# Fused attention and expert layer on eight cores: order of the second tile's input statistics, transposes and first rope

### Which function is being tuned?

```python
x = x + _layernorm(_L0_attn_ref(_layernorm(x), Wq, bq, Wkv, bkv, Wo, bo))   # x: (2, 2048, 512)
x = x + _layernorm(_L0_ffn_ref(_layernorm(x), gate_w, wd, bd, wu, bu, ws_d, bs_d, ws_u, bs_u))

# _L0_attn_ref: 16 query heads, 4 key/value heads, head size 32
q = (x @ Wq + bq); kv = (x @ Wkv + bkv)
q, k = apply_rope(q, pos), apply_rope(k, pos)        # x * cos + rotate_half(x) * sin
# chunks of 128 queries: the 16 first keys (meta) and a causal window of 128 keys
scores = einsum('bhqd,bhkd->bhqk', q_c, k_c) * scale
y = softmax(where(allowed, scores, -inf)) @ v_c
return y @ Wo + bo
# _L0_ffn_ref: 8 experts, the top 2 of them weighted, one shared expert
```

### What was edited?

Three orders change, and no instruction is added or removed. On DVE, the statistics of set 3 stand ahead of the first low part, its shift behind the first low part, its low part ahead of the rope of key part 0. On PE, the transposes of set 3 stand inside the product of key part 0, ahead of its third pass, instead of behind it. The rope of the second tile's first queries (`rope_first_queries(1)`, four operations on DVE) stands behind the maxima of chunk 2 instead of behind those of chunk 0.

```diff
@@ def turns():
-    uses = [(("xT", 0), "t0"), (("xT", 1), "t1"), (("xT", 2), "t2"), (("k", 0), "s0"), (("xT", 3), "s2"),
+    uses = [(("xT", 0), "t0"), (("xT", 1), "t1"), (("xT", 2), "t2"), (("xT", 3), "s2"), (("k", 0), "s0"),
             (("q_first", 0), "y"), (("q", 1), "t0")]
@@ TensorE
             def x_transposes(n):
+                turn_rows(n, take("xT", n))
+
+            def turn_rows(n, bank):
                 pe.wait_ge(xn_ready[n], 1)
-                bank, rows = take("xT", n), rows_of(n)
+                rows = rows_of(n)
                 for c in range(KC):
                     last = nc.tensor.transpose(bank[:, c * rows:(c + 1) * rows], xn_rows(n)[:, c * P:(c + 1) * P], ident[0:rows, 0:rows])
                 last.then_inc(t_full, 1)

-            def projection(use, m, cols, newest):
+            def projection(use, m, cols, newest, turned=None):
...
                 for c in range(KC):
                     nc.tensor.matmul(bank[:, 0:n], w_lo[:, m, c, :], xT_hi[:, c, cols], start=False, stop=False)
+                if use == ("k", 0):
+                    turn_rows(3, turned)
                 wait_emptied(pe, ("xT", newest))
                 for c in range(KC):
                     last = nc.tensor.matmul(bank[:, 0:n], w_hi[:, m, c, :], xT_lo[:, c, cols], start=False, stop=(c == KC - 1))
                 last.then_inc(t_full, 1)

             def keys(part):
-                projection(("k", part), K_PART, K_COLS[part], K_SETS[part])
+                turned = None if part else take("xT", 3)
+                projection(("k", part), K_PART, K_COLS[part], K_SETS[part], turned)
...
             keys(0)
-            x_transposes(3)
             queries(0)
             queries(1)
@@ VectorE
             normalise_in(META_SET)
+            variance_in(3)
             xT_low(0)
-            variance_in(3)
+            shift_in_of(3)
             xT_low(1)
-            shift_in_of(3)
             xT_low(META_SET)
+            xT_low(3)
             rope_in_bank(("k", 0), K_PART, kT[:, K_COLS[0]], K_COLS[0], k_roped[0])
-            xT_low(3)
             rope_first_queries(0)
...
                 maxima(c)
                 if c == 0:
                     rope_in_bank(("k", 1), K_PART, kT[:, K_COLS[1]], K_COLS[1], k_roped[1])
+                if c == 2:
                     rope_first_queries(1)
                 if c in (1, 2):
                     variance_in(c + 3)
```

### Where does the old version spend its time?

How to read it: one execution, slowest core, us unless ns; L and a number is a source line. 1 busy time by engine, 2 the same in 40 slices (tenths; PEclk the granted TensorE clock), 3 DMA queues, 4 the chain that set the end, 5 groups by cost and what they waited for, 6 DMA issues and landing times.

```text
span 157.2 us, 3194 instructions; the slowest of 8 cores (154.6 to 157.2 us)
## 1 busy us (share of the span) xinstructions
PE 143.5 (91%) x1146; PEld 116.1 (74%) x1146; DVE 105.3 (67%) x335; ACT 89.1 (57%) x237; POOL 66.7 (42%) x75
## 2 busy tenths in 40 slices
PE   6985998988999999999999999899999999999960
PEld 5764986755787777885666789799998888887840
DVE  1857579986872898568898579727854313458593
ACT  3247275798982786885898462024875235555141
POOL 0345876705646656710164156310572030551152
PEclk9999699999999999999999999999999999999997
DMA  4899960000000000069990000240000000000033
GB/s 139 130 285 317 327 201 2 0 6 0 0 4 0 0 0 8 0 211 258 295 415 32 0 4 0 67 133 6 0 0 0 0 0 0 4 0 0 0 131 136
DMA packets 4767, 12.24 MB, mean 78 GB/s; under 512 B 1024, under 2 KB 2048, under 8 KB 4368
## 3 DMA queue, kind: packets, MB, share of 16 engines
q1 hardware_dynamic: 4608, 11.51, 23.9%
q0 software_dynamic: 144, 0.52, 1.1%
HBM read 10.99 MB, written 1.05 MB: 77 GB/s over the span
## 4 chain that ended last, share of the span: by engine, by line
PE 68%; DVE 12%; ACT 6%; DMA 5%; issue 3%; POOL 2%; SPq 1%; POOLq 1%; DVEq 0%; ACTq 0%
PE t_bank L631 10%; PE s_bank L607 9%; DMA x_all<-early 5%; PE y_bank L506 5%; PE s_bank L468 5%; PE t_bank L607 5%; ACT probs L753 4%; PE t_bank L477 4%; PE t_bank L481 3%; PE t_bank L419 3%; PE y_bank L516 3%; PE y_bank L631 3%; PE t_bank L422 2%; PE t_bank L425 2%; PE y_bank L519 2%
## 5 line engine op out<-in xcount | busy, mean ns | idle before, releaser
L753 ACT ACTIVATE probs<-s_bank,neg_max 128x208 f32<-128x208 f32 x64 | 27.3, 440 | 13.4 <-DVE neg_max L1141 9.8
L1141 DVE CUSTOM_DVE_ANT_0 s_bank<-s_bank,mask_sb 128x208 f32<-128x208 f32 x64 | 22.0, 406 | 4.9 <-PE s_bank L468 4.9
L1030 POOL TENSOR_TENSOR wu_lo<-wu_raw,wu_hi 128x512 fp32r<-128x512 f32 x8 | 10.3, 1292 | 26.2 <-ACT wu_hi L704 17.2
L468 PE MATMUL s_bank<-kT,qT 32*64 32x208 f32 x256 | 12.8, 360 | 2.3 <-ACT probs L753 1.6
L753 ACT ACTIVATION_READ_ACCUMULATOR probs<-s_bank,neg_max 128x1 f32 x64 | 13.5, 211 | 0.0
L607 PE MATMUL s_bank<-x2T_hi,wd_hi 128*128 128x256 f32 (+1 forms) x36 | 11.7, 326 | 0.0
L1343 DVE TENSOR_TENSOR h_sb<-g_sb,s_bank 128x512 f32<-128x512 f32 x8 | 5.4, 684 | 9.4 <-PE s_bank L624 9.4
L607 PE MATMUL s_bank<-x2T_lo,wd_hi 128*128 128x256 f32 (+1 forms) x36 | 11.5, 319 | 0.0
L607 PE MATMUL s_bank<-x2T_hi,wd_lo 128*128 128x256 f32 (+1 forms) x36 | 11.5, 318 | 0.0
L1132 DVE COPY pT_rest<-t_bank 80x512 f32<-80x512 f32 x16 | 10.7, 671 | 0.3 <-PE t_bank L481 0.3
L477 PE MATMUL t_bank<-ident_sb,probs 128*128 128x128 f32 x64 | 10.5, 286 | 0.3 <-ACT probs L753 0.3
(11 more groups left out here) (202 smaller groups left out, 407.7 us busy)
## 6 DMA issues: line engine op xcount, KB each, us to landing
wd_raw<-wd SPq DMA_DIRECT2D x1, 2304.0 KB, 12.9
wu_raw<-wu SPq DMA_DIRECT2D x1, 2304.0 KB, 17.9
w_raw<-early SPq DMA_DIRECT2D x6, 256.0 KB, 7.7
wo_raw_sb<-early SPq DMA_DIRECT2D x1, 1024.0 KB, 11.1
x_all<-early SPq DMA_DIRECT2D x3, 256.0 KB, 3.4
out_rows<-x_all SPq DMA_DIRECT2D x3, 256.0 KB, 2.1
cs_sb<-early SPq DMA_DIRECT2D x2, 272.0 KB, 8.4
x_all<-early SPq DMA_DIRECT2D x1, 512.0 KB, 8.7
```

The lines of the kernel that those rows point to most:

```text
L468: last = nc.tensor.matmul(s_bank[g][h * HALF:(h + 1) * HALF, 0:WINDOW], qT[head, r, group, at:at + HALF], kT[head, WINDOW_AT[b]:WINDOW_AT[ ...
L753: nc.scalar.activation(probs[:, c % 2, g, :], s_bank[g][:, 0:WINDOW], ACT.Exp, bias=neg_max[:, c % 2, g:g + 1], scale=-1.0, accum_out=row_ ...
L1030: nc.gpsimd.tensor_tensor(wu_lo[:, e % BUFS, :], wu_raw[:, e, :], wu_hi[:, e % BUFS, :].bitcast(F32), ALU.subtract).then_inc(wu_lo_ready, 1)
L1141: nc.vector.tensor_tensor_reduce(out=s_bank[g][:, 0:WINDOW], in0=s_bank[g][:, 0:WINDOW], in1=mask_sb[:, c // REP, :], scale=-SCALE, scalar ...
```

### What were the times without the change?

| | |
|---|---|
| time, median of 3 runs | 159.59 us (158.03 to 173.55) |
| the profiled execution | 158.97 us, span of its slowest core 157.2 us |
| spans of the 8 cores | 154.6 to 157.2 us |
| PE, DVE, ACT, POOL busy | 91%, 67%, 57%, 42% of the span |
| chain that ended last | PE 68%, DVE 12%, ACT 6%, DMA 5% |

### What happened to the run time?

The kernel needs nearly the same time, 0.35% less.

| | before | after |
|---|---|---|
| time, median | 157.67 us (15 runs, the 3 of above among them) | 157.13 us (15 runs, 156.96 to 157.50) |
| ratio after to before, 95% interval | | 0.9965 (0.9948 to 0.9982) |
| the profiled execution | 158.97 us | 157.35 us |
| spans of the 8 cores | 154.6 to 157.2 us | 154.5 to 155.5 us |
| PE, DVE, ACT, POOL busy on the slowest core | 91%, 67%, 57%, 42% | 92%, 68%, 57%, 43% |

The kernel became 0.35% faster, 0.55 us of 157.67 (0.28 to 0.82). The level of before is lower than the 158.8 us on which the prediction stood.

The account below looks back on a forecast made before the run. PE is nearly always busy from chunk 4 on, so only a shift from the start-up and chunks 0 to 3 can be won: 0 to -0.6 us, likeliest -0.3, from about 158.8 gives 158.5 us, range 157.3 to 159.8.

Parts of the forecast that it names:

- the predicted level: Whole kernel before the change: about 158.8 us for the undisturbed runs, from which the forecast of 158.5 us was taken.
- the rope's move: Chunks 1 to 3: chunk 1 maxima about 0.85 us earlier, 1.45 us back in chunk 2, chunk 3 again at about 32.4.
- the new limit: Start-up: first query product ends near 16.6, DVE's key rope becomes the limit, scores come about 0.6 us earlier.
- the clock holds: Start-up, first query product: PE's granted clock does not fall again to 0.50; scores then come about 0.6 us earlier.
- the slow clock: Start-up, first query product: granted clock of 0.50; if it falls again, first scores stay near 19.7.
- the late load: Start-up: second tile's statistics start when its load lands, at 10.71 in either order, so transposed rows come no earlier.

### Why the gain came from the start-up, and why the predicted level was wrong

**The main cause.** The start-up order carries the gain. With the new start-up alone, and the rope left behind the maxima of chunk 0, the kernel took 157.11 us, a ratio of 0.9970 (0.9958 to 0.9982) to before; the whole change has 0.9965 (0.9948 to 0.9982). With the rope's move alone the ratio was 0.9989 (0.9975 to 1.0003), which cannot be told from no change. What the start-up wins is an earlier start of the second tile's reciprocal root on GpSimd: it begins 1.17 us after the meta rows' normalise instead of 1.69 (medians of the cores), because the statistics ahead of it start 0.60 us earlier. What follows the root hardly changed: from its start to the first maxima of chunk 0 it took 7.84 to 7.86 us on the seven cores of the kernel before whose granted clock was 1.00, and 7.76 to 7.78 us on all eight cores of the kernel after. About 0.5 and 0.1 us make up the lead of 0.62 us at chunk 0.

**Both halves of the start-up are needed.** With DVE's new order alone the kernel was 0.10% slower (157.72 us), with the transposes moved alone 0.80% slower (158.79 us); together they are 0.30% faster. DVE's order alone also starts the root earlier (1.30 us), but from there to chunk 0 it then takes 8.33 instead of 7.85 us; with the transposes alone the root is not earlier and that way takes 8.83 us. The rows of core 3 show what the pair does. Timeline of the kernel before: statistics of the second tile, their reciprocal root, its transposes, its low part, the third pass of the first query product, that product's rope, and the swap ahead of the first maxima.

```profile
9.37 0.67 DVE L1056 BATCH_NORM_STATS2 st_in<-x_all 128x6 f32<-128x512 f32 x1
...
10.53 0.55 POOL L935 TENSOR_TENSOR rs_in_sb<-ve_in,minus_half 128x1 f32<-128x1 f32 x1 [0.55 <-DVE ve_in L1060]
...
12.25 0.64 PE L410 MATMUL s_bank<-ident_sb,xn 128*128 128x128 f32 x4
...
14.38 0.68 DVE L1091 TENSOR_TENSOR xT_lo<-s_bank,xT_hi 128x512 fp32r<-128x512 f32 x1
...
15.11 0.77 PE L425 MATMUL y_bank<-xT_lo,w_hi 128*128 128x272 f32 x4 [0.25 <-DVE xT_lo L1091]
...
15.92 0.35 DVE L1101 SCALAR_TENSOR_TENSOR qT<-y_bank,b_col_sb,cs_sb 128x128 f32<-128x128 f32 x1 [0.86 <-PE y_bank L425]
...
18.02 0.01 DVE L1122 LOAD_MASK_SELECT q_swap<-q_rows  x1 [0.69 <-ACT q_rows L738]
```

The same of the kernel after, on its core 3 (whose meta rows were ready 0.48 us later, 9.32 against 8.84), with the first maxima as the last line:

```profile
9.24 0.67 DVE L1061 BATCH_NORM_STATS2 st_in<-x_all 128x6 f32<-128x512 f32 x1
...
10.43 0.54 POOL L940 TENSOR_TENSOR rs_in_sb<-ve_in,minus_half 128x1 f32<-128x1 f32 x1
...
12.11 0.66 PE L413 MATMUL s_bank<-ident_sb,xn 128*128 128x128 f32 x4 [0.63 <-ACT xn L726]
...
13.44 0.69 DVE L1096 TENSOR_TENSOR xT_lo<-s_bank,xT_hi 128x512 fp32r<-128x512 f32 x1 [1.36 <-ACT xT_hi L709]
...
14.62 0.66 PE L430 MATMUL y_bank<-xT_lo,w_hi 128*128 128x272 f32 x4
...
15.96 0.34 DVE L1106 SCALAR_TENSOR_TENSOR qT<-y_bank,b_col_sb,cs_sb 128x128 f32<-128x128 f32 x1
...
17.42 0.01 DVE L1127 LOAD_MASK_SELECT q_swap<-q_rows  x1
...
18.19 0.38 DVE L1146 CUSTOM_DVE_ANT_0 s_bank<-s_bank,mask_sb 128x208 f32<-128x208 f32 x1 [0.30 <-PE s_bank L474]
```

The statistics no longer stand behind the first low part, the low part no longer behind the key rope, so PE's third pass does not wait and DVE goes from the key rope into the query rope without a gap. In medians over the cores, counted from the end of the meta rows' normalise, the first query product ends 1.03 us earlier (6.01 against 7.04). Only 0.38 us of that reach the start of its rope (6.70 against 7.08), because the key rope on DVE now starts 1.17 us later (4.78 against 3.61) and has become the limit. The swap ahead of the first maxima, for which DVE waited 0.69 us before, no longer waits, and DVE waits 0.30 us for the scores in its place; so the first maxima of chunk 0 are 0.62 us earlier (8.92 against 9.54).

The Trainium skill (Perfetto Trace Analysis, Optimization Strategy) says that a kernel can have several regimes with different most-contended engines, and that one looks, within the stretch in question, for an engine's gaps and for what blocks it there. This trace agrees: PE is busy for over 90% of the span, yet in this stretch the order of work on DVE and GpSimd set the time.

**What limits the start-up now.** After the change the root begins on every core right behind GpSimd's low part of the first weight piece. On cores 2, 3, 6 and 7 this costs next to nothing (the root starts at 1.11 to 1.12 us), but on cores 0 and 4, where ACT wrote the rounded weight late, the root starts at 2.22 and 2.34 us and the first maxima come at 10.00 and 10.12 us, behind the 9.54 us that were the median before. The rows of core 4, the slowest of its execution:

```profile
9.69 0.15 DVE L1065 TENSOR_SCALAR ve_in<-mv_in 128x1 f32<-128x1 f32 x1
...
9.93 1.28 POOL L944 TENSOR_TENSOR w_lo<-w_raw,w_hi 128x512 fp32r<-128x512 f32 x1 [1.67 <-ACT w_hi L709]
...
11.17 0.55 POOL L940 TENSOR_TENSOR rs_in_sb<-ve_in,minus_half 128x1 f32<-128x1 f32 x1
...
11.76 0.21 DVE L1085 TENSOR_SCALAR shift_in<-mv_in,rs_in_sb 128x1 f32<-128x1 f32 x1 [1.31 <-POOL rs_in_sb L940]
```

Core 6 of the kernel before had the same delay, with the root at 2.20 and the first maxima at 10.06 us; on such a core earlier statistics win nearly nothing.

**Nearly right: the rope's move is mostly paid back.** The prediction said that the maxima of chunk 1 would come 0.85 us earlier without the rope, and that chunk 2, where the rope's 1.45 us then stand, would give all of it back, with DVE's wait of 0.72 us at chunk 3 paying for the rest. With the move alone, chunks 1 and 2 came 0.80 us earlier, and 0.21 us were left at chunk 3, on every core. The prediction's own terms leave 0.12 us (0.85 and 0.72 against 1.45), which it put at nothing, and the rope took 1.40 us in the rows (23.46 to 24.86), not 1.45. The rope's work changed places on an engine with hardly another gap in these chunks (on core 0 before, DVE was busy for 7.97 of the 8.39 us from 23.30 up to that wait), and the wait of 0.72 us was used up. Behind the new start-up the rope's move is worth 0.11 us between chunk 0 and chunk 3 (11.76 us without it, 11.65 with it), too little to be seen in the times of 157.11 and 157.13 us.

**Right in the new limit, lucky in the number.** The prediction said that, if the clock holds, the key rope becomes the limit and the scores come 0.6 us earlier. The clock was 1.00 on every core of the changed kernel in that stretch, the key rope did become the limit, and chunk 0 came 0.62 us earlier. But the 0.6 us was reckoned for a core with a late load, against scores at the slow clock, with transposes no earlier than before. Measured were cores at a clock of 1.00 on both sides, and their lead came with transposes that were 0.56 us earlier. One core with the new start-up alone shows what is left when the load is late: DVE waited 0.52 us for it, the root started at 1.70 us, as in the kernel before (1.69), and chunk 0 came at 9.48 us, 0.06 us ahead of the 9.54 before. That the two numbers agree is luck.

**Wrong: the weight of the slow clock, and the late load.** The prediction took a stretch at a granted clock of 0.50, and statistics that wait for their load until 10.71 us, as the usual case, and concluded that the transposed rows come no earlier. Both belonged to core 0 alone, the slowest of that execution. There the late load accounts for 1.14 us (the root started at 2.83 against 1.69 us), and the stretch at the slow clock for about 1.0 us (8.89 against 7.85 us from the root to the first maxima). On the seven other cores the clock was 1.00 there, the load had landed, and DVE reached the statistics 0.53 us (median) after the meta rows, held up by the first low part; they started 0.60 us earlier after the change, and the transposes 0.56 us earlier (medians). So the likeliest gain was put at 0.3 us, where 0.55 (0.28 to 0.82) was measured.

**Wrong: the level.** The range of 157.3 to 159.8 us stood on 158.8 us for the kernel before, the level of its few early runs (158.03 and 159.59 us, and 158.97 us for the profiled execution). Over 15 runs the same kernel has 157.67 us. This term was 1.1 us too high, nearly four times the gain that was forecast, and it alone put the measured 157.13 us below the range: 157.67 less the forecast 0.3 us would have been 157.4, and the range moved down by 1.1 us would have held the measured time. Why the early runs took longer is not shown.

**What stays open.** Of the 0.62 us at chunk 0, 0.44 us are seen at chunk 15. Little of the rest is lost on a core: from the first maxima of chunk 0 to those of chunk 15 it took 62.30 us before and 62.38 us after (medians over the cores of each core's own way), and the two medians of the lead fall on different cores. On core 2 of the kernel after it took 62.77 us, and why is not shown. All these numbers are from one execution of each kernel. DVE's start-up order holds three moves (statistics, shift and low part), which were tried only together, and moving GpSimd's piece of weight behind the root was not tried. A core whose load lands as late as on core 0 of before (1.05 us of waiting) was not met by the changed order.

### What carries over to other kernels?

Moving a piece of work within a busy engine pays only as far as the old place was delaying something and the new place has a wait to fill: here 1.40 us of work taken away made the next two chunks 0.80 us earlier, filled a later wait of 0.72 us, and 0.21 us were left behind it. When two engines hand data back and forth in program order, try both orders together; here the one half alone cost 0.1% and the other 0.8%, while the pair gained 0.3%. When an earlier step hands its result to another engine, look at what stands in that engine's queue: here a piece of 1.28 us on GpSimd delayed that result by up to 1.2 us on two cores of eight. And read the trace of all cores before taking the slowest one as typical: its waits may be those of a late load, and a level taken from three runs can be further off than the effect.

### What did the runs show of the hardware that was not expected?

On three of the 48 core traces (eight cores of six kernels) the granted clock of TensorE fell to 0.50 in the start-up, each on one core alone. Windows of the kernel before with only the rope moved, on its core 3 (length, busy time of PE, PEld, DVE, ACT, POOL, then clock, DMA share, GB/s):

```profile
9.00:10.00 1.00, 0.00 (x0) 0.00 (x0) 1.00 (x1) 0.14 (x1) 1.00 (x1) 1.00 1.05 315
10.00:11.00 1.00, 0.66 (x5) 0.62 (x6) 1.00 (x3) 0.21 (x1) 0.00 (x1) 1.00 0.97 266
11.00:12.00 1.00, 1.00 (x8) 0.83 (x7) 0.93 (x4) 0.12 (x1) 0.03 (x1) 0.89 1.01 331
12.00:13.00 1.00, 0.87 (x4) 0.55 (x3) 0.93 (x3) 0.20 (x1) 0.52 (x1) 0.50 1.01 332
```

PE had nothing to do from 9.00 to 10.00, waiting for the meta rows, and the clock fell only after PE had been busy again, to 0.50, which is 1.2 of 2.4 GHz. The Trainium skill (TensorE: Matmul & The Clock Gate, Part 1) names these two levels and ties the lower one to an engine that has been idle; this trace agrees on both levels, and the fall here too came behind an idle stretch. On core 0 of the kernel before, the fall came between 15.00 and 16.00, behind idle stretches of 1.67 and 0.69 us; its chunk 0 began 11.72 us after the meta rows against a median of 9.54, of which 1.14 us are its late load and about 1.0 us the slow clock, and its span was 157.2 us where the median of all 8 cores was 155.1.
